# Six expert jobs in two twin pairs in place of five jobs with a big one, the second products of the two-batch jobs turned, and first steps chunk by chunk

## The chip, the cores and the metric

One Trainium2 chip, all 8 cores, one launch. Each core handles 8 of the 64 batches by itself. The metric is the device time in microseconds of the slowest core. In the text PE is TensorE, ACT ScalarE, DVE VectorE, POOL GpSimd, SP SyncE.

## The reference

Every batch `x[b]` (64 tokens by 256) goes through three two-layer blocks of width 1024: the expert that its label names, and two shared blocks. A softmax gate, worked out from the first token of each block's output, weighs the three, and `x` is added.

```python
B, S, D, F, E = (8, 512, 256, 1024, 5)
s0 = _dense(x, swi[0], swo[0]); s1 = _dense(x, swi[1], swo[1])     # relu(x @ wi) @ wo
h = jax.nn.relu(jnp.einsum('bsd,bdf->bsf', x, wi[type_label]))
eo = jnp.einsum('bsf,bfd->bsd', h, wo[type_label])
gate_in = jnp.concatenate([eo[:, 0], s0[:, 0], s1[:, 0]], axis=-1)
w = jax.nn.softmax(jax.nn.relu(gate_in @ g1) @ g2, axis=-1)[:, :, None, None]
return x + eo * w[:, 0] + s0 * w[:, 1] + s1 * w[:, 2]
```

All data is float32. The real shapes are 64 batches, S = 64, D = 256, F = 1024, 5 experts.

## The kernel before

A core has 512 tokens (8 batches of 64). D is 2 chunks of 128 and F is 8 chunks of 128; a *step* is one of the 8 chunks of F: a hidden product into one of four PSUM banks (`hid`), relu on ACT into `h_hi`, and later the second product ("project"), which is owed for some steps so that ACT and DVE have time.

Two kinds of arithmetic occur. *Plain* float32 matmuls are recorded as two passes each. *Split* products take three float32r matmuls for one: a value is cut into a high part (ACT copies it to float32r: `upper`, and relu for `h_hi`) and a low part (DVE subtracts: `lower`, `h_low`), and hi*hi + lo*hi + hi*lo is summed. A weight matrix of 1 MB (`raw`) thus costs two `upper` on ACT and two `lower` on DVE.

The order on PE is: shared block A (its first 4 steps plain, the rest split), the expert jobs, shared block B (two halves of 256 tokens, all split). The steps are numbered; block B begins with step `B0`, and `h_used`, `hid_full`, `h_hi_done`, `h_lo_done` count steps.

The labels are only known at run time, so the expert work is cut into jobs that fit any mix of labels. A job has one expert and room for a fixed number of batches (`TAKES`). DVE works out which expert each job serves (`take_first`, `take_two`, `name_rows`), POOL fetches that expert's two matrices with an indirect DMA each (`gather`), and the batches are copied into *slots* (`xs_raw`). Jobs 0 and 1 in order of running have 2 batches each and are plain; the third (`BIG`) has 4 batches and is split; the last two have one batch each and run as a *pair* (twins): their 64-token sides sit in the two halves of PE's columns, their hidden products come out turned (`hidden_pair`), are turned back by transposes (`turn_hidden`), and the second products again come out turned (`project_pair`, `turn_pair`). The second product of this pair stands inside block B: behind step `B0 + 1`, its transposes behind `B0 + 3`.

What sets the order: PE, ACT and DVE each run a list written out by hand; on ACT, `beside[s]` holds what follows the relu of step s. SP and POOL start DMAs in the order of their code, each behind the waits ahead of it. The raw buffers of a job are reused by later jobs (`raw_job`), so a gather also waits for the buffer.

```python
raw_job = [raw[4:6], raw[6:8], raw[0:2], raw[4:6], raw[0:2]]
...
beside[B0 + 1].append(drain_pair)
beside[B0 + 3].append(drain_turned)
beside[B0 + LAG].append(to_batches)
```

`to_batches` puts the expert output back into batch order; `gate_known`, on PE behind the hidden product of `B0 + 6`, needs it.

Of the kernel before, what the change touches and what calls it, by code (L numbers as in the profile page):

```python
# [28 lines left out]
P = 128  # L29
# [23 lines left out]
WIA_ENDS = (0, 1, 2, 4, 6, 8)  # L53
PLAIN_PIECE = (0, 1, 2, 2)
LAG = 4
KNOWN = 6
# [9 lines left out]
PAIR0_STEP = FC * (1 + JOBS - len(PAIR))  # L66
PAIRH = 2
B0 = PAIR0_STEP + 2 * PAIRH
STEPS = B0 + HALVES * FC

def job0(n):
    return FC * (1 + n)

def chunk_of(s):

    return (s - B0) % FC if s >= B0 else s % FC

def is_split(s):

    return s < FC or job0(BIG) <= s < job0(BIG) + FC or s >= B0

# [8 lines left out]
T_LATER = T_PART + 1  # L93
# [4 lines left out]
def constants():  # L98
# [5 lines left out]
    t[:, T_PART] = np.arange(P)  # L104
    t[:, T_LATER:] = S * np.triu(np.ones((B, B)), 1).ravel()
# [3 lines left out]
def build(nc):  # L109
# [3 lines left out]
    x_in = dram("x_in", [HALVES, DC, P, HTOK])  # L113
# [9 lines left out]
    with ctx:  # L123
# [16 lines left out]
        wiB_hi, wiB_lo = sb("wiB_hi", [P, WCOL], F32R), sb("wiB_lo", [P, WCOL], F32R)  # L140
# [4 lines left out]
        xs_raw = sb("xs_raw", [P, DC, SLOTS * S])  # L145
        xs_hi, xs_lo = sb("xs_hi", [P, DC, BIGTOK], F32R), sb("xs_lo", [P, DC, BIGTOK], F32R)
# [4 lines left out]
        e_slots = sb("e_slots", [P, DC, SLOTS * S])  # L151
# [19 lines left out]
        top, whole, job_lab = sb("top", [P, JOBS - 2 + 8]), sb("whole", [P, JOBS], I32), sb("job_lab", [P, JOBS])  # L171
# [9 lines left out]
        x_loaded = [[sem(f"x_loaded{h}{c}") for c in range(DC)] for h in range(HALVES)]  # L181
        woA_loaded = [sem("woA_loaded0"), sem("woA_loaded1")]
# [6 lines left out]
        xs_done, xs_hi_done, xs_lo_done = sem("xs_done"), sem("xs_hi_done"), sem("xs_lo_done")  # L189
# [3 lines left out]
        drained, s_drained = sem("drained"), sem("s_drained")  # L193
        pair_drained, pair_turned = sem("pair_drained"), sem("pair_turned")

        place_step, rows_named, placed, slots_cleared = sem("place_step"), sem("rows_named"), sem("placed"), sem("slots_cleared")
# [13 lines left out]
        for src, hi, lo in ((raw_A[1], wo_hi, wo_lo), (raw_job[BIG][0], wi_hi, wi_lo), (raw_job[BIG][1], wo_hi, wo_lo),  # L210
                            (raw_B[0], wiB_hi, wiB_lo), (raw_B[1], wo_hi, wo_lo)):
            PIECES += [(src, hi, lo, 0, H), (src, hi, lo, H, WCOL)]
        A_WI, A_WO, BIG_WI, BIG_WO, B_WI, B_WO = range(0, len(PIECES), 2)
        PIECE_LOADED = wiA_loaded[-2:] + woA_loaded + [w for w in (*gathered[BIG], *wB_loaded) for _ in range(2)]

# [4 lines left out]
        def tokens(n):  # L220

            o = SLOT0[RUNS[n]] * S
            return o, TAKES[RUNS[n]] * S

# [5 lines left out]
        def columns(eng, b):  # L230

            return bass.ds(eng.value_load(slot_col[0:1, bass.ds(b, 1)], min_val=0, max_val=(SLOTS - 1) * S), S)

# [13 lines left out]
        def _(sp):  # L247
# [4 lines left out]
            def load_x(half):  # L252
                sp.dma_start(x_raw[:, 0, half * HTOK:(half + 1) * HTOK], x_in[half, 0]).then_inc(x_loaded[half][0], 16)  # L253
# [718 lines left out]
```

## Time and profile before

| | us |
|---|---|
| median of 3 runs | 107.12 (95.92, 107.12, 107.36) |
| profiled execution, whole | 95.77 |
| its span, first to last instruction of the slowest core (core 2) | 94.0 |
| spans of the 8 cores | 93.1 to 94.0 |
| PE busy | 88.7 (94%) |
| DVE busy, ACT busy, POOL busy | 42.4, 42.1, 18.9 |
| read from HBM | 16.11 MB |

The three runs fall into two groups; the profiled execution is of the group of the shortest, and all stage times below are from it. Busy shares of an engine are averages over stages; the chain of work that ended last tells which engine set the end in each.

### The profile page before, as it was taken

The numbers are of one execution on the slowest core, as the hardware profiler recorded it, in microseconds if no ns is written. First come the engines' busy times: TensorE is split into PE (matmuls) and PEld (weight loads), VectorE is DVE, ScalarE is ACT, GpSimd is POOL, SyncE is SP. The second block draws the span as 40 slices with busy tenths as digits, with TensorE's granted clock in tenths as the row PEclk, the third lists the DMA queues.
The fourth block names the chain that finished last, engine by engine and source line by source line (L and its number), as shares of the span: only waits on it lengthen the run. The fifth ranks groups of instructions, "written<-read, shape, count | busy, mean of one in ns | idle before, by whom it ended". The sixth has DMA issues, their size and how long they took to land.

```text
span 94.0 us, 1665 instructions; the slowest of 8 cores (93.1 to 94.0 us)
## 1 busy us (share of the span) xinstructions
PE 88.7 (94%) x606; PEld 76.6 (82%) x606; DVE 42.4 (45%) x95; ACT 42.1 (45%) x97; POOL 18.9 (20%) x23
## 2 busy tenths in 40 slices
PE   5994999999999999999999999999999999999970
PEld 3373878888888899999999844986897999999960
DVE  0286569993200205572237800019233310589970
ACT  0502499608021379682177222286386111179400
POOL 6004740047400000066500000000000000059500
PEclk9999999999999999999999999999999999999999
DMA  2979999999789602996999993540000000000042
GB/s 53 225 172 254 323 387 352 328 296 356 206 279 310 269 14 52 387 429 166 345 258 321 307 303 157 162 174 0 0 0 0 7 0 0 0 7 0 3 144 79
DMA packets 4600, 16.74 MB, mean 178 GB/s; under 512 B 880, under 2 KB 2288, under 8 KB 3056
## 3 DMA queue, kind: packets, MB, share of 16 engines
q0 software_dynamic: 1440, 10.49, 34.6%
q1 hardware_dynamic: 2448, 5.58, 18.7%
q10 hardware_dynamic: 704, 0.57, 2.1%
q8 instruction: 5, 0.08, 0.4%
q14 instruction: 3, 0.02, 0.1%
HBM read 16.11 MB, written 0.52 MB: 177 GB/s over the span
## 4 chain that ended last, share of the span: by engine, by line
PE 88%; DMA 7%; SPq 1%; DVE 1%; issue 0%
PE hid L339 25%; PE out_bank L370 21%; PE job_bank L370 10%; PE job_bank L379 8%; PE hid L348 8%; DMA raw<-swi_in 7%; PE hid L358 6%; PE hid L424 4%; PE job_bank L445 4%; PE hid L436 1%; SPq L250 1%; PE job_bank L534 1%; PE job_bank L518 1%; DVE last L904 0%; DVE acc L909 0%; SPq L253 0%
## 5 line engine op out<-in xcount | busy, mean ns | idle before, releaser
L720 DVE SCALAR_TENSOR_TENSOR h_lo<-hid,h_hi 128x256 fp32r<-128x256 f32 (+1 forms) x32 | 15.1, 487 | 16.5 <-ACT h_hi L588 16.3
L588 ACT ACTIVATE h_hi<-hid 128x256 fp32r<-128x256 f32 (+1 forms) x32 | 13.6, 434 | 16.6 <-PE hid L339 13.3
L370 PE MATMUL out_bank<-h_hi,wo_hi 128*128 128x256 f32 (+1 forms) x40 | 13.5, 336 | 0.0
L370 PE MATMUL out_bank<-h_lo,wo_hi 128*128 128x256 f32 (+1 forms) x40 | 13.0, 326 | 0.0
L370 PE MATMUL out_bank<-h_hi,wo_lo 128*128 128x256 f32 (+1 forms) x40 | 13.0, 326 | 0.0
L726 DVE TENSOR_TENSOR wo_lo<-raw,wo_hi 128x1024 fp32r<-128x1024 f32 x6 | 7.3, 1222 | 10.8 <-ACT wo_hi L615 10.8
L286 POOL DMA_INDIRECT raw<-wi_in,row_of x5 | 5.7, 1133 | 22.9 <-PE job_bank L379 14.9
L379 PE MATMUL job_bank<-h_plain,raw 128*128 128x128 f32 x64 | 9.8, 275 | 0.0
L358 PEld LDWEIGHTS hid<-x_raw,raw 128*128 128x128 f32 x32 | 6.7, 211 | 3.7 <-DMA raw<-swi_in 2.6
L348 PE MATMUL hid<-xs_raw,raw 128*128 128x128 f32 x64 | 9.6, 275 | 0.0
L339 PE MATMUL hid<-x_hi,wiB_hi 128*128 128x256 f32 x32 | 9.5, 296 | 0.0
L358 PE MATMUL hid<-x_raw,raw 128*128 128x256 f32 x32 | 8.1, 412 | 1.2 <-DMA raw<-swi_in 1.2
L315 POOL TENSOR_TENSOR acc<-e_out,gate 128x512 f32<-128x512 f32 x1 | 1.8, 1797 | 37.1 <-DVE gate L883 37.1
L339 PE MATMUL hid<-x_lo,wiB_hi 128*128 128x256 f32 x32 | 9.0, 283 | 0.0
L339 PE MATMUL hid<-x_hi,wiB_lo 128*128 128x256 f32 x32 | 9.0, 282 | 0.0
L588 ACT ACTIVATE h_plain<-hid 128x128 f32<-128x128 f32 x16 | 4.4, 281 | 10.1 <-PE hid L348 10.0
L348 PEld LDWEIGHTS hid<-xs_raw,raw 128*128 128x128 f32 x64 | 8.6, 191 | 0.3
L379 PEld LDWEIGHTS job_bank<-h_plain,raw 128*128 128x128 f32 x64 | 8.5, 192 | 0.0
L370 PEld LDWEIGHTS out_bank<-h_hi,wo_hi 128*128 128x128 f32 x40 | 7.6, 190 | 0.9 <-issue 0.4
L370 PEld LDWEIGHTS out_bank<-h_hi,wo_lo 128*128 128x128 f32 x40 | 7.6, 190 | 0.6
L370 PEld LDWEIGHTS out_bank<-h_lo,wo_hi 128*128 128x128 f32 x40 | 7.6, 190 | 0.5
L370 PE MATMUL job_bank<-h_hi,wo_hi 128*128 128x256 f32 x24 | 7.1, 295 | 0.0
(112 smaller groups left out, 168.4 us busy)
## 6 DMA issues: line engine op xcount, KB each, us to landing
raw<-swo_in SPq DMA_DIRECT2D x2, 512.0 KB
raw<-swi_in SPq DMA_DIRECT2D x1, 1024.0 KB, 6.0
raw<-swo_in SPq DMA_DIRECT2D x1, 1024.0 KB
raw<-swi_in SPq DMA_DIRECT2D x3, 256.0 KB, 6.3
g_sb<-g_in SPq DMA_DIRECT2D x1, 768.0 KB
x_raw<-x_in SPq DMA_DIRECT2D x2, 128.0 KB, 4.7
raw<-swi_in SPq DMA_DIRECT2D x2, 128.0 KB, 3.5
x_raw<-x_in ACTq DMA_DIRECT2D x2, 128.0 KB, 3.7
```

Source lines behind the costliest of these rows:

```text
L286: pool.indirect_dma_start(raw_job[n][i][:, :], None, w, bass.IndirectOffsetOnAxis(row_of[:, RUNS[n]:RUNS[n] + 1], 0)).then_inc(gathered[n] ...
L315: pool.tensor_tensor(by_token(acc, 1), by_token(e_out, 1), gate_of(0), ALU.mult).then_inc(pool_step, 1)
L339: mm = pe.matmul(hid[s % HIDS][:, 0:n], w[:, o:o + P], x[:, c, x0:x0 + n], start=(c == 0 and i == 0), stop=(c == DC - 1 and i == 2))
L348: mm = pe.matmul(hid[s % HIDS][:, 0:n], w[:, o:o + P], x[:, c, x0:x0 + n], start=(c == 0), stop=(c == DC - 1))
L358: mm = pe.matmul(hid[f][:, half * HTOK:(half + 1) * HTOK], raw_A[0][:, o:o + P], x_raw[:, c, half * HTOK:(half + 1) * HTOK], start=(half = ...
L370: mm = pe.matmul(to[m], w[:, o:o + P], h[:, f, 0:n], start=(f == 0 and i == 0 and not (m and shared_bank)), stop=(f == FC - 1 and i == 2), ...
L379: mm = pe.matmul(to[m], w[:, o:o + P], h_plain[:, f, 0:n], start=(f == 0 and m == 0), stop=(f == FC - 1), skip_group_check=True)
L424: mm = pe.matmul(to[i * S:(i + 1) * S], xs_raw[:, c, x0:x0 + S], w[:, half, c], start=(c == 0), stop=(c == DC - 1), skip_group_check=True)
L445: mm = pe.matmul(job_bank[1][i * S:(i + 1) * S, 0:D], h_plain[:, f, i * S:(i + 1) * S], raw_job[n][1][:, f * D:(f + 1) * D], start=(f == 0 ...
L588: act.activation(to[:, chunk_of(s), 0:n], hid[s % HIDS][:, 0:n], ACT.Relu).then_inc(h_hi_done, 1)
L720: dve.scalar_tensor_tensor(out=h_lo[:, f, 0:n], in0=hid[s % HIDS][:, 0:n], scalar=0.0, in1=h_hi[:, f, 0:n].bitcast(F32), op0=ALU.max, op1= ...
L726: dve.tensor_tensor(lo[:, a:b], src[:, a:b], hi[:, a:b].bitcast(F32), ALU.subtract).then_inc(w_lo_done, 1)
```

## The change

- **Jobs.** `TAKES` becomes (2, 2, 1, 1, 1, 1): six jobs, 8 slots in place of 10. The four-batch split job is gone. There are two twin pairs, (2, 3) ahead of the two-batch jobs and (4, 5) behind them: twins, two, two, twins.
- **Second products of the two-batch jobs** were plain, with the weights held and 128 tokens passing. Now they are split and turned: `h_hi`/`h_lo` (128 tokens) are held, a row of 256 weight columns passes, so one step is 3 matmuls of 256 columns; the result is copied out (`keep_job`), transposed (`turn_job`) and drained. Their `wo` therefore needs `upper` and `lower`; job 0's goes through `wi_hi`/`wi_lo`, and the separate tiles `wiB_hi`/`wiB_lo` are gone, so block B's first matrix now waits until job 0's second product is done.
- **Steps in fours.** Four hidden products of a job, then four second products, alternating as written below (`hidden_group`, `project_group`).
- **First steps.** x comes in by chunk of D (256 KB each, both on SP) instead of by half of the tokens, the first four steps' weights are laid out by chunk, and the 16 plain matmuls of 256 columns become 8 of 512.
- **DMA order.** Gathers: `wi` of jobs 2 and 3, `wo` of 2 and 3, job 0, then 1, then `wi` of 4 and 5, then their `wo`. SP starts block B's `wi` behind job 1's `wo`, its `wo` behind job 4's, the gate's weights behind job 5's. Two raw buffers more (10).
- On DVE, six small chained operations in place of nine name the jobs (`take_twos`, `take_ones`).

```diff
-TAKES = (4, 2, 2, 1, 1)
-RUNS = (1, 2, 0, 3, 4)
+TAKES = (2, 2, 1, 1, 1, 1)
 JOBS = len(TAKES)
-SLOTS = sum(TAKES)
-SLOT0 = [0] * JOBS
-for _n, _j in enumerate(RUNS[1:]):
-    SLOT0[_j] = SLOT0[RUNS[_n]] + TAKES[RUNS[_n]]
-BIG = 2
-PAIR = (3, 4)
-PAIR0 = SLOT0[RUNS[PAIR[0]]] * S
-BIG0, BIGTOK = SLOT0[RUNS[BIG]] * S, TAKES[RUNS[BIG]] * S
+SLOT0 = [sum(TAKES[:n]) for n in range(JOBS)]
+TWOS = 2
+PAIRS = ((2, 3), (4, 5))
 SMALLTOK = 2 * S
 PLAIN = 4
-WIA_ENDS = (0, 1, 2, 4, 6, 8)
-PLAIN_PIECE = (0, 1, 2, 2)
+WIA_ENDS = (0, 1, 2, 3, 4, 6, 8)
...
-        raw = [sb(f"raw{i}", [P, WCOL]) for i in range(8)]
+        raw = [sb(f"raw{i}", [P, WCOL]) for i in range(10)]
         raw_A, raw_B = raw[0:2], raw[2:4]
-        raw_job = [raw[4:6], raw[6:8], raw[0:2], raw[4:6], raw[0:2]]
+        raw_job = [raw[8:10], raw[0:2], raw[4:6], raw[6:8], raw[4:6], raw[6:8]]
...
-            load_x(0)
-            for i in range(PLAIN_PIECE[-1] + 1):
-                load_wiA(i)
-            load_x(1)
-            for i in range(PLAIN_PIECE[-1] + 1, len(wiA_loaded)):
+            for c in range(DC):
+                sp.dma_start(x_raw[:, c], x_in[c]).then_inc(x_loaded[c], 16)
+                for i in range(2):
+                    load_wiA(2 * c + i)
+            for i in range(2 * DC, len(wiA_loaded)):
...
-            sp.wait_ge(gathered[BIG][1], 16)
-            sp.dma_start(raw_B[0][:, :], block_of(swi_in[1], 0, WCOL)).then_inc(wB_loaded[0], 16)
-            sp.dma_start(raw_B[1][:, :], block_of(swo_in[1], 0, WCOL)).then_inc(wB_loaded[1], 16)
             sp.dma_start(eye[:, :], eye_in).then_inc(eye_loaded, 16)
             sp.dma_start(fold[:, :], fold_in).then_inc(g_loaded, 16)
-            sp.wait_ge(gathered[PAIR[1]][1], 16)
+            sp.wait_ge(gathered[1][1], 16)
+            sp.dma_start(raw_B[0][:, :], block_of(swi_in[1], 0, WCOL)).then_inc(wB_loaded[0], 16)
+            sp.wait_ge(gathered[PAIRS[1][0]][1], 16)
+            sp.dma_start(raw_B[1][:, :], block_of(swo_in[1], 0, WCOL)).then_inc(wB_loaded[1], 16)
+            sp.wait_ge(gathered[PAIRS[1][1]][1], 16)
...
             pool.wait_ge(rows_named, 1)
+            for i in range(2):
+                for n in PAIRS[0]:
+                    gather(n, (i,))
             gather(0)
-            gather(1)
...
+            pool.wait_ge(hid_full, PLAIN)
+            pool.wait_ge(w_lo_done, A_WI + 2)
+            gather(1, (0,))
             pool.wait_ge(w_lo_done, A_WO + 2)
-            pool.wait_ge(hid_full, PLAIN)
-            gather(2)
-            pool.wait_ge(h_used, job0(1))
-            gather(3, (0,))
-            pool.wait_ge(w_lo_done, BIG_WO + 2)
-            gather(4, (0,))
-            gather(3, (1,))
-            gather(4, (1,))
+            gather(1, (1,))
+            pool.wait_ge(hid_full, pair0(0) + PAIRH)
+            for n in PAIRS[1]:
+                gather(n, (0,))
+            pool.wait_ge(h_used, pair0(0) + 2 * PAIRH)
+            for n in PAIRS[1]:
+                gather(n, (1,))
...
-            def hidden_half(f, half):
-                pe.wait_ge(wiA_loaded[PLAIN_PIECE[f]], 16)
-                for c in range(DC):
-                    pe.wait_ge(x_loaded[half][c], 16)
-                    o = (f * DC + c) * P
-                    mm = pe.matmul(hid[f][:, half * HTOK:(half + 1) * HTOK], raw_A[0][:, o:o + P],
-                                   x_raw[:, c, half * HTOK:(half + 1) * HTOK], start=(half == 0 and c == 0),
-                                   stop=(c == DC - 1), skip_group_check=True)
-                if half == HALVES - 1:
-                    mm.then_inc(hid_full, 1)
+            def hidden_first(c):
+                pe.wait_ge(x_loaded[c], 16)
+                for f in range(PLAIN):
+                    if f % 2 == 0:
+                        pe.wait_ge(wiA_loaded[2 * c + f // 2], 16)
+                    o = (c * PLAIN + f) * P
+                    mm = pe.matmul(hid[f][:, :], raw_A[0][:, o:o + P], x_raw[:, c], start=(c == 0), stop=(c == DC - 1))
+                    if c == DC - 1:
+                        mm.then_inc(hid_full, 1)
...
             def project_job(s, n):
-                f, (_, ntok) = s % FC, tokens(n)
-                to = [job_bank[n % 2][:, m * ntok:(m + 1) * ntok] for m in range(DC)]
-                if f == 0 and n >= 2:
-                    pe.wait_ge(drained, n - 1)
-                if n == BIG:
-                    pe.wait_ge(w_lo_done, BIG_WO + 1 + (f >= FC // 2))
-                    pe.wait_ge(h_lo_done, splits_to(s))
-                    project_split(s, to, ntok, True)
-                else:
-                    if f == 0:
-                        pe.wait_ge(gathered[n][1], 16)
-                    pe.wait_ge(h_hi_done, s + 1)
-                    project_plain(s, to, raw_job[n][1], ntok)
+                f = chunk_of(s)
+                if n == 1 and f == 0:
+                    pe.wait_ge(drained, 1)
+                pe.wait_ge(w_lo_done, (J0_WO, J1_WO)[n] + 1 + (f >= FC // 2))
+                pe.wait_ge(h_lo_done, splits_to(s))
+                w_hi, w_lo = job_wo[n]
+                for i, (h, w) in enumerate(((h_hi, w_hi), (h_lo, w_hi), (h_hi, w_lo))):
+                    mm = pe.matmul(job_bank[1 - n][:, 0:D], h[:, f, 0:SMALLTOK], w[:, f * D:(f + 1) * D], start=(f == 0 and i == 0),
+                                   stop=(f == FC - 1 and i == 2), skip_group_check=True)
+                mm.then_inc(h_used, 1)
+            def turn_job(n):
+                pe.wait_ge(eye_loaded, 16)
+                pe.wait_ge(job_kept, n + 1)
+                for m in range(DC):
+                    t = pe.transpose(job_bank[1 - n][:, D + m * P:D + (m + 1) * P], pair_out[:, m * P:(m + 1) * P], eye[:, :])
+                t.then_inc(job_turned, 1)
...
+            def hidden_group(n, g):
+                x0, ntok = tokens(n)
+                for f in range(g * TOGETHER, (g + 1) * TOGETHER):
+                    if f == 0:
+                        pe.wait_ge(gathered[n][0], 16)
+                        pe.wait_ge(xs_done, B)
+                    hidden_plain(job0(n) + f, raw_job[n][0], xs_raw, x0, ntok)
+            def project_group(n, g):
+                for f in range(g * TOGETHER, (g + 1) * TOGETHER):
+                    project_job(job0(n) + f, n)
+            while len(owed) > 1:
                 owed.pop(0)()
-            for n in range(BIG + 1):
-                x0, ntok = tokens(n)
-                for f in range(FC):
-                    s = job0(n) + f
-                    if n == BIG:
-                        if f == 0:
-                            pe.wait_ge(xs_lo_done, 1)
-                        if f % (FC // 2) == 0:
-                            pe.wait_ge(w_lo_done, BIG_WI + 1 + f // (FC // 2))
-                        hidden_split(s, wi_hi, wi_lo, xs_hi, xs_lo, 0, ntok)
-                    else:
-                        if f == 0:
-                            pe.wait_ge(gathered[n][0], 16)
-                            pe.wait_ge(xs_done, B)
-                        hidden_plain(s, raw_job[n][0], xs_raw, x0, ntok)
-                    owe(lambda s=s, n=n: project_job(s, n))
-            hidden_pair(0)
+            for half in range(PAIRH):
+                hidden_pair(0, half)
             owed.pop(0)()
-            hidden_pair(1)
-            owed.pop(0)()
-            owed.pop(0)()
-            turn_hidden(0)
-            owed.pop(0)()
-            turn_hidden(1)
+            for half in range(PAIRH):
+                turn_hidden(0, half)
+            hidden_group(0, 0)
+            for half in range(PAIRH):
+                project_pair(0, half)
+            hidden_group(0, 1)
+            turn_pair(0)
+            project_group(0, 0)
+            hidden_group(1, 0)
+            project_group(0, 1)
+            hidden_group(1, 1)
+            turn_job(0)
+            project_group(1, 0)
+            for half in range(PAIRH):
+                hidden_pair(1, half)
+            project_group(1, 1)
+            for half in range(PAIRH):
+                turn_hidden(1, half)
...
-                if s == B0 + 1:
-                    pe.wait_ge(drained, 2)
-                    for g in range(FC):
-                        project_pair(g)
-                if s == B0 + 3:
-                    turn_pair()
+                if s == B0:
+                    for i in range(PAIRH):
+                        project_pair(1, i)
+                    turn_job(1)
+                if s == B0 + 2:
+                    turn_pair(1)
...
+            last_of = [[job0(n) + (g + 1) * TOGETHER - 1 for g in range(2)] for n in range(TWOS)]
+            for k in (J0_WO, J0_WO + 1):
+                beside[last_of[0][0]].append(lambda k=k: upper(k))
+            beside[last_of[0][0]].append(lambda: drain_pair(0))
+            beside[last_of[0][1]] += [lambda: upper(J1_WO), lambda: drain_turned(0), lambda: look_up(B // 2, B // 2 + 2)]
+            beside[last_of[1][0]] += [lambda: keep_job(0), lambda: upper(J1_WO + 1), lambda: look_up(B // 2 + 2, B)]
+            beside[last_of[1][1]] += [lambda: drain_job(0), drain_A]
+            beside[pair0(1)].append(lambda: upper(B_WI))
+            beside[pair0(1) + 1] += [lambda: upper(B_WI + 1), lambda: keep_job(1)]
+            beside[B0] += [lambda: drain_job(1), lambda: drain_pair(1)]
+            beside[B0 + 1].append(lambda: upper(B_WO))
+            beside[B0 + 2] += [lambda: upper(B_WO + 1), lambda: drain_turned(1)]
...
-            steps_B(B0, B0 + KNOWN)
+            steps_B(B0, B0 + 2)
+            lower(B_WO)
+            steps_B(B0 + 2, B0 + 3)
+            lower(B_WO + 1)
+            steps_B(B0 + 3, B0 + KNOWN)
```

How the order of instructions moves, at the places that matter here. First PE, between block A and the jobs. Before, plain steps of a two-batch job (L348 hidden, L379 second product) lead into the split four-batch job (L339):

```order
L348 MATMUL hid<-xs_raw,raw 128x128 x2
L379 MATMUL job_bank<-h_plain,raw 128x128 x2
L339 MATMUL hid<-xs_hi,wi_hi 128x256
L339 MATMUL hid<-xs_lo,wi_hi 128x256
L339 MATMUL hid<-xs_hi,wi_lo 128x256
L339 MATMUL hid<-xs_hi,wi_hi 128x256
L339 MATMUL hid<-xs_lo,wi_hi 128x256
L339 MATMUL hid<-xs_hi,wi_lo 128x256
```

Now, behind the last step of block A (L370), the first pair's transposes, four hidden products of job 0, the pair's second products, four more, the pair's transposes, and the turned second products of job 0 (L390, weights `wi_hi`/`wi_lo`):

```order
L370 MATMUL out_bank<-h_hi,wo_lo 128x512
L434 MATMUL hid<-eye,pair_h 128x128 x8
L349 MATMUL hid<-xs_raw,raw 128x128 x8
L446 MATMUL job_bank<-raw,h_plain 64x256 x16
L349 MATMUL hid<-xs_raw,raw 128x128 x8
L457 MATMUL job_bank<-eye,pair_out 128x128 x2
L390 MATMUL job_bank<-wi_hi,h_hi 128x256
L390 MATMUL job_bank<-wi_hi,h_lo 128x256
L390 MATMUL job_bank<-wi_lo,h_hi 128x256
```

The four-batch job's six matmuls a step have gone, and a whole pair stands in the stretch.

POOL, the gathers behind the first four (six now), before and after:

```order
L286 DMA raw<-wi_in,row_of 128x2048 [waits hid_full,w_lo_done]
L286 DMA raw<-wo_in,row_of 128x2048
L286 DMA raw<-wi_in,row_of 128x2048 [waits h_used]
L286 DMA raw<-wi_in,row_of 128x2048 [waits w_lo_done]
L286 DMA raw<-wo_in,row_of 128x2048 x2
```

```order
L284 DMA raw<-wi_in,row_of 128x2048 [waits w_lo_done,hid_full]
L284 DMA raw<-wo_in,row_of 128x2048 [waits w_lo_done]
L284 DMA raw<-wi_in,row_of 128x2048 [waits hid_full]
L284 DMA raw<-wi_in,row_of 128x2048
L284 DMA raw<-wo_in,row_of 128x2048 [waits h_used]
L284 DMA raw<-wo_in,row_of 128x2048
```

The last two `wo` now wait for the first pair's second products (`h_used`).

ACT, from the relu of step `B0` to the one ahead of `to_batches`, before and after:

```order
L588 ACTIVATE h_hi<-hid 128x256 [waits h_used,hid_full]
L615 ACTIVATE wo_hi<-raw 128x1024 [waits h_used,woB_loaded]
L588 ACTIVATE h_hi<-hid 128x256 [waits h_used,hid_full]
L626 ACTIVATE e_slots<-job_bank 128x2x256 [waits h_used]
L631 ACTIVATE pair_out<-job_bank 128x256 [waits h_used]
L588 ACTIVATE h_hi<-hid 128x256 [waits h_used,hid_full] x2
L635 ACTIVATE e_slots<-job_bank 128x2x128 [waits pair_turned]
L588 ACTIVATE h_hi<-hid 128x256 [waits h_used,hid_full]
```

```order
L594 ACTIVATE h_hi<-hid 128x256 [waits h_used,hid_full]
L640 ACTIVATE e_slots<-job_bank 128x2x128 [waits job_turned]
L644 ACTIVATE pair_out<-job_bank 128x256 [waits h_used]
L594 ACTIVATE h_hi<-hid 128x256 [waits h_used,hid_full]
L624 ACTIVATE wo_hi<-raw 128x1024 [waits h_used,woB_loaded]
L594 ACTIVATE h_hi<-hid 128x256 [waits h_used,hid_full]
L624 ACTIVATE wo_hi<-raw 128x1024 [waits h_used,woB_loaded]
L649 ACTIVATE e_slots<-job_bank 128x2x128 [waits pair_turned]
L594 ACTIVATE h_hi<-hid 128x256 [waits h_used,hid_full] x2
```

Both pieces of block B's `wo` (L624) have moved behind the pair's second products and ahead of the pair's last drain.

## Rows read from the trace of the kernel before

**Rows 1.** The page: header, busy time, and tenths or GB/s in 40 slices

```profile
span 94.0 us, 1665 instructions; the slowest of 8 cores (93.1 to 94.0 us)
...
PE 88.7 (94%) x606; PEld 76.6 (82%) x606; DVE 42.4 (45%) x95; ACT 42.1 (45%) x97; POOL 18.9 (20%) x23
...
GB/s 53 225 172 254 323 387 352 328 296 356 206 279 310 269 14 52 387 429 166 345 258 321 307 303 157 162 174 0 0 0 0 7 0 0 0 7 0 3 144 79
```

**Rows 2.** Chain that ended last: start us, us, piece

```profile
2.12 6.34 DMA raw<-swi_in
...
8.51 5.45 PE hid L358 x24
...
13.99 4.37 PE hid L339 x18
18.36 1.36 PE out_bank L370 x6
...
42.70 0.45 PE job_bank L379 x4
43.14 0.72 PE hid L339 x6
...
49.94 0.72 PE job_bank L370 x6
...
53.53 1.87 PE hid L424 x8
...
59.80 0.44 PE hid L436 x4
...
61.39 1.43 PE hid L339 x12
62.81 3.60 PE job_bank L445 x32
...
68.05 0.22 PE job_bank L457 x2
68.27 0.72 PE hid L339 x6
...
71.86 0.57 PE job_bank L518 x8
...
91.42 0.42 DVE acc L909
```

**Rows 3.** PE timeline, 4.5 to 9.5 us: start us, us, instruction

```profile
4.57 2.70 PE L358 MATMUL hid<-x_raw,raw 128*128 128x256 f32 x8
8.51 1.35 PE L358 MATMUL hid<-x_raw,raw 128*128 128x256 f32 x5 [1.23 <-DMA raw<-swi_in]
```

**Rows 4.** Groups of instructions on PE, 5 to 6 us: count, busy us, mean ns

```profile
L358 PE MATMUL hid<-x_raw,raw 128*128 128x256 f32 x4 | 1.8, 615 | 0.0
```

**Rows 5.** Windows: us, busy time by engine, granted clock, DMA share, GB/s

```profile
0.00:8.91 8.91, 6.68 (x14) 3.77 (x15) 4.02 (x22) 1.49 (x3) 2.25 (x7) 1.00 0.75 174
8.91:24.00 15.09, 15.05 (x68) 12.42 (x67) 10.96 (x22) 9.84 (x18) 6.39 (x9) 1.00 0.99 335
...
44.00:58.00 14.00, 14.00 (x103) 11.07 (x101) 5.38 (x10) 5.39 (x12) 1.87 (x2) 1.00 0.93 293
```

**Rows 6.** SP's timeline: block B's first matrix is issued

```profile
34.71 0.33 SPq L265 DMA_DIRECT2D raw<-swi_in  x1
```

**Rows 7.** ACT's timeline

```profile
8.91 1.15 ACT L663 ACTIVATE x_hi<-x_raw 128x512 fp32r<-128x512 f32 x2 [5.24 <-DMA x_raw<-x_in]
...
63.13 1.06 ACT L615 ACTIVATE wo_hi<-raw 128x1024 fp32r<-128x1024 f32 x1
64.08 0.38 ACT L588 ACTIVATE h_hi<-hid 128x256 fp32r<-128x256 f32 x1
...
69.30 2.14 ACT L648 ACTIVATE e_out<-e_slots 128x128 f32 x8
```

**Rows 8.** DVE's timeline: both low parts of block B's second matrix

```profile
63.00 2.44 DVE L726 TENSOR_TENSOR wo_lo<-raw,wo_hi 128x1024 fp32r<-128x1024 f32 x2 [9.23 <-ACT wo_hi L615]
```

More of the change, by code:

```diff
@@ L178, in build @@
         job_bank = [bank(f"job_bank{i}") for i in range(2)]
-        x_loaded = [[sem(f"x_loaded{h}{c}") for c in range(DC)] for h in range(HALVES)]
-        woA_loaded = [sem("woA_loaded0"), sem("woA_loaded1")]
+        x_loaded, woA_loaded = [sem("x_loaded0"), sem("x_loaded1")], [sem("woA_loaded0"), sem("woA_loaded1")]
         wB_loaded = [sem("wiB_loaded"), sem("woB_loaded")]
@@ L373, in project_split @@
                 mm.then_inc(h_used, 1)
-            def project_plain(s, to, w, n):
-                f = chunk_of(s)
-                for m in range(DC):
-                    o = f * D + m * P
-                    mm = pe.matmul(to[m], w[:, o:o + P], h_plain[:, f, 0:n], start=(f == 0 and m == 0),
-                                   stop=(f == FC - 1), skip_group_check=True)
-                mm.then_inc(h_used, 1)
             def project_A(s):
@@ L469, in _ @@
                 pe.matmul(hid[HIDS - 1][:, :], ones[:, :], ones[:, 0:1].to_broadcast([P, 512]), start=True, stop=True)
-            for half in range(HALVES):
-                for f in range(PLAIN):
-                    hidden_half(f, half)
+            for c in range(DC):
+                hidden_first(c)
             for s in range(FC):
@@ L660, in _ @@
             for c in range(DC):
-                for half in range(HALVES):
-                    act.wait_ge(x_loaded[half][c], 16)
+                act.wait_ge(x_loaded[c], 16)
                 act.activation(x_hi[:, c], x_raw[:, c], ACT.Copy).then_inc(x_hi_done, 1)
@@ L700, in _ @@
             for s in range(STEPS):
[L701 to L707 removed]
+                if is_split(s):
+                    relu(s, TOK if s < FC else HTOK if s >= B0 else SMALLTOK)
+                else:
+                    p = int(s >= pair0(1))
+                    i = s - pair0(p)
+                    if i < PAIRH:
+                        keep_pair(p, i)
+                    else:
+                        relu_pair(p, i - PAIRH)
                 for fn in beside[s]:
@@ L827, in _, with group_low @@
                 h_low(s, TOK)
-            dve.wait_ge(xs_hi_done, 1)
-            dve.tensor_tensor(xs_lo[:, :, :], xs_raw[:, :, BIG0:BIG0 + BIGTOK], xs_hi[:, :, :].bitcast(F32),
-                              ALU.subtract).then_inc(xs_lo_done, 1)
-            for k in range(BIG_WI, BIG_WO + 2):
-                lower(k)
-            for f in range(FC):
-                h_low(job0(BIG) + f, BIGTOK)
-                if f == 3:
-                    lower(B_WI)
-                if f == 6:
-                    lower(B_WI + 1)
-            lower(B_WO)
-            lower(B_WO + 1)
+            def group_low(n, g):
+                for f in range(g * TOGETHER, (g + 1) * TOGETHER):
+                    h_low(job0(n) + f, SMALLTOK)
+            group_low(0, 0)
+            lower(J0_WO)
+            lower(J0_WO + 1)
+            group_low(0, 1)
+            lower(J1_WO)
+            group_low(1, 0)
+            lower(J1_WO + 1)
+            group_low(1, 1)
+            lower(B_WI)
+            lower(B_WI + 1)
             def steps_B(first, end):
```

206 lines of the change are left out of this document (96 added, 110 removed).

## The prediction

> **What bounds the kernel now.** I read the page first, then the chain of work that ended last, then windows and the timelines of single engines. The page says that PE is busy 94% of the span and no other engine more than 45% [rows 1]. The chain confirms it as a limit and not only a share: from the piece at 8.51 us until the last DVE operation at 91.42 it is PE, piece behind piece, but for gaps of some hundredths [rows 2]. So the time is: PE's start, plus the sum of its matmuls, plus a tail of DVE and the store. Every PE microsecond that goes or comes counts in full until something else is late. The granted clock is 1.00 in each window [rows 5]. DMA is the second thing to watch: it moves 335 GB/s from 8.91 to 24 us and 293 GB/s from 44 to 58 us, at shares of 0.99 and 0.93 of its time [rows 5], and is idle only around 33 to 37 us and behind 63 us [rows 1].
>
> **The sum, made against the profiled execution (span 94.0 us, whole 95.77, so 1.77 us lie around it).**
>
> *Four-batch job, removed.* A split step of 256 columns is six matmuls and takes 0.72 us, hidden or second product (the pieces at 43.14 and 49.94 [rows 2]). Eight steps of each: 16 x 0.72 = −11.5 us.
>
> *Second products of the two-batch jobs.* A plain step takes 0.45 us (the L379 piece at 42.70 [rows 2]), 16 of them 7.2 us. The new step is three float32r matmuls of 256 columns. This order of operands (hidden values held, weights passing) isn't in the trace. Nearest below and above: the split step of six at the same shape, halved, 0.36 us, and the plain step that it replaces, 0.45. I take 0.36, since shape and type are the same: 16 x 0.36 = 5.8, so −1.4 us; with 0.45 it is nothing.
>
> *A second pair, added.* Hidden products 2 x 1.87, transposes 2 x 0.44, second products 3.60, last transposes 0.22 [rows 2]: 3.74 + 0.88 + 3.60 + 0.22 = +8.4 us. Both jobs' turned outputs need two transposes each, 2 x 0.22 = +0.4 us.
>
> *The first steps.* Before, 32 passes of 256 columns; now 16 of 512: the same columns. 24 passes took 5.45 us [rows 2], 0.227 each, so all 32 take 7.3 us at that rate. The first ones were slower: four at 5 to 6 us have a mean of 615 ns [rows 4] against a step of 0.227, so PE started at the lower of its two rates, although the clock is shown as 1.00. Eight passes took 2.70 us from 4.57, 0.9 us more than at the fast rate, and then PE was idle for 1.23 us until the 256 KB piece of weights landed at 8.46 [rows 2, 3]. Now PE needs x's first chunk (256 KB) and 128 KB of weights to start, the same bytes as before (two x halves of 128 KB and one of weights), so I let it start at 4.6. One chunk's eight passes of 512 last until 4.6 + 3.6 + 0.9 = 9.1. Ahead of the second chunk 0.98 MB must have come; before, 1.09 MB had come when ACT could take up x at 8.91 [rows 7], and 174 GB/s was the mean until then [rows 5], so about 8.4 us. No idle time is left: PE is done at 9.1 + 3.6 = 12.7 instead of 13.96, −1.3 us. The bounds: nothing gained (the second chunk lands at 10.4), or −1.5 (the gap and its restart). For the split steps at 12.7, ACT must take up the weights ahead: relu of step 0 can run at 10.0, the two `upper` of 0.6 behind it, `lower` by 12 us; this is just in time.
>
> *Costs nothing.* Naming the jobs, slots for 8 batches and not 10, POOL's memset: beside PE's block A, several us ahead of their use. Job 0 and 1's `wo` cost ACT four `upper` and DVE four `lower` as the big job's weights did. Their cover is the pair's and job's PE work; DVE now also has 16 small `h_low`. Walking the lists, the tightest is the start of the second pair, which needs the low part of job 1's fifth step about 0.1 us before it is there at worst.
>
> Without waits the sum is −11.5 − 1.4 + 8.4 + 0.4 − 1.3 = −5.4 us.
>
> **What is late next.** Block B's step `B0` began at 61.39 [rows 2]. Now it begins at 61.39 − 1.3 − 11.5 − 1.4 + 8.4 + 0.2 (one job's transposes; the other's stand behind it) = 55.9 (unrounded). Behind it 3.60 + 0.22 + 0.72: step `B0 + 1` ends at 61.1, its relu (0.38 [rows 7]) at 61.5. Only then comes the first `upper` of block B's `wo` on ACT. Before, both were done before the pair's second products were. 1.06 us for it [rows 7], 1.22 for DVE's part [rows 8]: 63.8. PE's first second product of block B wants it at 55.9 + 5 x 0.72 + 3.60 + 2 x 0.22 = 63.5. **Wait 0.3 us.** On ACT follow relu, the second `upper`, the pair's last drain, two relus (64.9) and `to_batches`, 2.14 us [rows 7]: 67.0 to 67.1. The gate's known part wants it behind step `B0 + 6`, at about 66.7. **Wait 0.4 us.** Queued behind the waiting matmuls are all of PE's later ones, so both count in full: +0.7.
>
> **DMA.** Twelve gathers of 1.05 MB, both shared blocks (4.19), x (0.52) and small things: 17.4 MB must have come when ACT wants block B's `wo` at 61.5; before it were two gathers less. By 24 us 174 x 8.91 + 335 x 15.09 = 6.6 MB have come [rows 5]. The hole at 33 to 37 us closes, as the next gathers are issued before it. The 10.8 MB left take 32 us at 335 GB/s, 37 us at 293: the data ends at 56 or 61. A landing was seen 1.8 us after the stream had dried (slice ending at 32.9 in [rows 1], issue at 34.71 in [rows 6]): seen at 58 or 63. Wanted at 61.5: three us early, or 1.3 late. The expected mix (335 until 38, about 300 after it) gives 60, so I book nothing, and keep +1.3 to 2 for the range. The second pair's `wi` and `wo` are wanted at about 49.5 and 56.6 and come out at the same few tenths to either side, because their gathers wait only for the first pair (POOL at about 31.5 and 39.5 us).
>
> The Trainium skill (HBM Reference) gives two cores that share a memory domain about 358 GB/s each. The best long row here is 335 and the late one 293, so the trace stays below it. By 358 the 10.8 MB would be there at 54 us and no wait of this kind could arise; by the row of 293 it costs 1.3 us. The rows decide here.
>
> **Forecast.** 94.0 − 5.4 + 0.7 = 89.3 us of span, with 1.77 around it 91.1 us. The three runs shown have their median at 107.12, a group of two longer ones; the shortest, 95.92, stands 0.15 from the profiled execution. My numbers are for executions like these two.
>
> **Rivals.**
>
> *Weights come late, by little (chance 0.20).* The saturated late rate stays at 293 GB/s or the queue stands still between a landing and the issue that waits for it (SP's wait for job 4's `wo` and job 5's). For it: the window of 44 to 58 us was already busy 0.93 of the time at 293. Against: 335 for 15 us early. Price 1.3 to 2.2 us: 92.4 to 93.3.
>
> *The first steps give nothing (0.10).* x's two chunks are now on SP's queue alone, the weights' pieces between them; if the second chunk lands at 10.4, the 1.3 us are gone: 92.4. For it: PE waited for just this queue. Against: the bytes ahead are fewer.
>
> *It does more (0.08).* Waits in block B don't show because ACT or PE are some tenths elsewhere: 90.3.
>
> *The jobs wait at several places, or the turned product takes 0.45 a step (0.08).* +1.4 with some waits, 93.5 to 95.8.
>
> *Slower (0.04).* One mechanism: DMA becomes the limit. The point from which it decides: the saving of 4.7 us is eaten when block B's `wo` is seen 4.7 us after 61.5, at 66.2, its data at 64.4: 10.8 MB in 40.4 us, under 267 GB/s. At 256 GB/s the time is 97.7. For it: slices of 166 and 258 GB/s stand in the page; against: no long window with a full queue lay under 293.
>
> *The forecast itself:* 0.50.
>
> **How the numbers follow.** Forecast 91.1. From 90.0 (rival three, part of it) to 93.7 (rivals one and two whole): 0.80 and a little more. A measurement of this kernel can tell about 2% from no change, 93.9 us. Faster by over 2%: 0.50 + 0.20 + 0.10 + 0.08, less 0.03 for two rivals at once, = 0.85. Within 2%: 0.11. Slower by over 2%: 0.04.
>
> **What would show it.** The chain should still be PE from some 4.6 us with no idle stretch at 7 to 8.5. L390 should show 48 matmuls in steps of 0.12 us. Step `B0`'s hidden product should start at 55.9, the first project of block B should wait for `wo_lo` of DVE by some tenths, the gate's first group (L525) for `e_out` of ACT. DMA should be full from 2 to 60 us with no hole at 33 us. The forecast is wrong if PE shows waits for gathered weights or for block B's `wo` of more than 1 us, if its first steps end after 13.5 us, or if the L390 step isn't 0.36.

## Result and the profile after

The changed kernel takes 102.44 us (median of 10, 102.09 to 102.82), where the kernel before took 97.12 (10 runs, 95.70 to 107.36). The forecast was 91.1. The ratio is 1.067, interval 1.058 to 1.075, but it isn't one of like with like: in all executions of the changed kernel at least one pair of neighbouring cores runs at a granted clock (the share of TensorE's full clock that it is given) of 0.83 on average, and in the kernel before, to go by the times, in 3 of 10, which took 107 us where the others took 95.7 to 98.3. So the change is slower because such executions became the rule. Where both kernels have such a pair, the changed one is faster, 102.4 against 107.1 us.

The spans of the changed kernel show it (us and mean granted clock; cores 0 to 2 are like 3 to 5):

```profile
core 3: 99.8 us, clock 0.831
core 4: 100.3 us, clock 0.830
core 5: 100.0 us, clock 0.832
core 6: 88.5 us, clock 1.000
core 7: 89.0 us, clock 1.000
```

Six cores are at 0.83 with about 100 us, two at 1.00 with 88.5 and 89.0, where the kernel before had 93.1 to 94.0 [rows 1]. My span was 89.3. The page of the slowest core tells the same as [rows 1], PE busy nearly always and DMA full until about 60 us, but the clock is below one from the fifth slice to the end:

```profile
span 100.3 us, 1541 instructions; the slowest of 8 cores (88.5 to 100.3 us)
...
PE 95.5 (95%) x540; PEld 73.8 (74%) x540; DVE 42.3 (42%) x99; ACT 42.8 (43%) x95; POOL 19.6 (20%) x24
...
PEclk9999888888888888888888888888888888888887
...
GB/s 22 265 218 304 302 358 337 337 327 327 343 353 323 346 278 261 268 314 330 330 310 255 265 322 192 7 0 0 0 0 0 0 7 0 0 0 0 0 138 72
```

Core 0 in windows (us, busy time by engine, granted clock, DMA share, GB/s). The clock is 1.00 until 12 us and 0.81 afterwards, with PE full in both:

```profile
10.00:12.00 2.00, 2.00 (x6) 0.64 (x4) 1.31 (x3) 2.00 (x5) 1.70 (x2) 1.00 1.03 341
13.00:15.00 2.00, 2.00 (x9) 1.65 (x9) 2.00 (x4) 1.69 (x3) 1.48 (x2) 0.81 0.96 312
```

Quarter-microsecond windows give the moment: 12.25 us on core 0, 12.5 on 1, 9.5 and 9.75 on 2 and 3, 10.0 and 10.25 on 4 and 5. Cores fall in pairs, in or just behind the first steps (L360), and here they stay at 0.81 to the end. It is neither of PE's two rates (1.2 and 2.4 GHz) but 0.81 of the upper.
On core 6, which didn't fall, the chain that ended last can be laid beside [rows 2] (start us, us, piece):

```profile
1.65 4.93 DMA raw<-swi_in
6.58 0.04 issue
6.63 5.42 PE hid L360 x12
...
12.09 4.36 PE hid L340 x18
...
27.33 3.58 PE hid L422 x16
...
35.16 3.60 PE job_bank L446 x32
...
40.97 1.43 PE job_bank L390 x12
...
55.14 0.71 PE hid L340 x6
55.85 3.60 PE job_bank L446 x32
...
60.86 1.06 ACT wo_hi L624
61.92 0.02 issue
61.94 1.24 DVE wo_lo L737
63.18 0.04 issue
63.22 0.98 PE out_bank L370 x6
...
66.36 0.57 PE job_bank L525 x8
```

This is the forecast chain: first steps done at 12.05, block B at 55.1, and the one new wait, PE for DVE's low part of block B's `wo`.

### The profile page after: what moved, and what is told of

Same layout as the page of the kernel before. It is cut to its first block, busy times and chain, and to the rows that moved or that the text cites. A ratio compares the mean times of both kernels' runs of the same rounds, so it can differ in the third digit from the quotient of the medians.

```text
span 100.3 us, 1541 instructions; the slowest of 8 cores (88.5 to 100.3 us)
## 1 busy us (share of the span) xinstructions
PE 95.5 (95%) x540; PEld 73.8 (74%) x540; DVE 42.3 (42%) x99; ACT 42.8 (43%) x95; POOL 19.6 (20%) x24
## 4 chain that ended last, share of the span: by engine, by line
PE 92%; DMA 4%; DVE 1%; SPq 0%; issue 0%
PE out_bank L370 23%; PE hid L340 19%; PE hid L349 9%; PE job_bank L446 9%; PE hid L422 9%; PE hid L360 8%; PE job_bank L390 7%; DMA raw<-swi_in 4%; PE job_bank L370 3%; PE hid L434 2%; PE job_bank L541 1%; PE job_bank L399 1%; PE job_bank L525 1%; PE job_bank L457 1%; DVE last L917 0%; DVE acc L922 0%
## 5 line engine op out<-in xcount | busy, mean ns | idle before, releaser
L731 DVE SCALAR_TENSOR_TENSOR h_lo<-hid,h_hi 128x128 fp32r<-128x128 f32 (+2 forms) x40 | 16.3, 422 | 34.4 <-ACT h_hi L594 34.2
L594 ACT ACTIVATE h_hi<-hid 128x128 fp32r<-128x128 f32 (+2 forms) x40 | 15.0, 385 | 18.0 <-PE hid L340 11.1
L370 PE MATMUL out_bank<-h_hi,wo_hi 128*128 128x256 f32 (+1 forms) x40 | 14.7, 367 | 0.0
L370 PE MATMUL out_bank<-h_hi,wo_lo 128*128 128x256 f32 (+1 forms) x40 | 14.2, 356 | 0.0
L370 PE MATMUL out_bank<-h_lo,wo_hi 128*128 128x256 f32 (+1 forms) x40 | 14.2, 356 | 0.0
L340 PE MATMUL hid<-x_hi,wi_hi 128*128 128x256 f32 (+1 forms) x40 | 14.0, 349 | 0.0
L340 PE MATMUL hid<-x_hi,wi_lo 128*128 128x256 f32 (+1 forms) x40 | 13.2, 330 | 0.0
L340 PE MATMUL hid<-x_lo,wi_hi 128*128 128x256 f32 (+1 forms) x40 | 13.2, 330 | 0.0
L370 PEld LDWEIGHTS out_bank<-h_hi,wo_hi 128*128 128x128 f32 x40 | 8.7, 219 | 2.4 <-issue 1.5
L340 PEld LDWEIGHTS hid<-x_hi,wi_hi 128*128 128x128 f32 x40 | 8.8, 220 | 0.8 <-issue 0.5
L370 PEld LDWEIGHTS out_bank<-h_hi,wo_lo 128*128 128x128 f32 x40 | 8.8, 219 | 0.7
L370 PEld LDWEIGHTS out_bank<-h_lo,wo_hi 128*128 128x128 f32 x40 | 8.8, 220 | 0.7
L340 PEld LDWEIGHTS hid<-x_lo,wi_hi 128*128 128x128 f32 x40 | 8.8, 220 | 0.4
L340 PEld LDWEIGHTS hid<-x_hi,wi_lo 128*128 128x128 f32 x40 | 8.8, 220 | 0.4
L422 PE MATMUL hid<-raw,xs_raw 128*64 128x512 f32 x32 | 8.9, 705 | 0.0
L446 PE MATMUL job_bank<-raw,h_plain 128*64 128x256 f32 x64 | 8.9, 440 | 0.0
```

The lines of the kernel that those rows point to most:

```text
L340: mm = pe.matmul(hid[s % HIDS][:, 0:n], w[:, o:o + P], x[:, c, x0:x0 + n], start=(c == 0 and i == 0), stop=(c == DC - 1 and i == 2))
L370: mm = pe.matmul(to[m], w[:, o:o + P], h[:, f, 0:n], start=(f == 0 and i == 0 and not (m and shared_bank)), stop=(f == FC - 1 and i == 2), ...
L422: mm = pe.matmul(to[i * S:(i + 1) * S], xs_raw[:, c, x0:x0 + S], w[:, half, c], start=(c == 0), stop=(c == DC - 1), skip_group_check=True)
L446: mm = pe.matmul(job_bank[p][i * S:(i + 1) * S, 0:D], h_plain[:, f, i * S:(i + 1) * S], raw_job[n][1][:, f * D:(f + 1) * D], start=(f == 0 ...
L594: act.activation(h_hi[:, chunk_of(s), 0:n], hid[s % HIDS][:, 0:n], ACT.Relu).then_inc(h_hi_done, 1)
L731: dve.scalar_tensor_tensor(out=h_lo[:, f, 0:n], in0=hid[s % HIDS][:, 0:n], scalar=0.0, in1=h_hi[:, f, 0:n].bitcast(F32), op0=ALU.max, op1= ...
```

## The experiments

A "fallen pair" is a pair of cores (0 and 1, and so on) with a mean granted clock under 0.96 in one execution; each execution has four pairs, and one fallen pair is enough to make the time that of a fallen core. Chips differ much in this, so each run is read against the kernel before on the same chip. The changed kernel itself ran beside them on two chips only (e3, e15).

**Front undone, front alone** (one chip). The first steps, x loads and weight pieces of one kernel put into the other.

```diff
 # e1, in the changed kernel; e2 is the reverse, in the kernel before
-            for c in range(DC):
-                hidden_first(c)
+            for half in range(HALVES):
+                for f in range(PLAIN):
+                    hidden_half(f, half)
```

> The changed kernel with its first steps, x loads and their weights as they were before (halves of 256 columns, pieces of 256 KB). In the changed kernel's profile cores 6 and 7 run at a granted clock of 1.00 with spans of 88.5 and 89.0 us, the others at 0.83 with 100 us, the clock falling around 10 to 12.5 us, in the first steps or right behind them. Theory 1 (the new first steps, 16 passes of 512 columns without the idle time of 1.2 us, bring the clock down): with them undone the clock stays at 1.00 on all cores in most executions, span 89.8 to 90.5, whole about 92 us. Theory 2 (the whole program's denser PE work brings it down, wherever): still some cores at 0.83 in nearly every execution, whole 102 to 104 us.

> The kernel before with the new first steps, x loads and weight pieces alone. Theory 1 (the new first steps bring the clock down): at 1.00 in few executions; some cores at 0.83 with a span near 105 us, whole 105 to 107 us, a core at 1.00 about 92.7 us. Theory 2 (the rest of the change does it): mostly 1.00, span 92.7, whole 94.5 us, 1.3 less than before. Also tells what the first steps gain by themselves, forecast as 1.3 us.

Front undone: 8 of 20 pairs fell, cores without a fall 89.6 to 92.5 us, whole 103.9. Front alone: 46 of 48, whole 106.47. The kernel before: 24 of 52, whole 107.05. So the new first steps raise the falls by themselves; the rest of the change doesn't add any that can be seen. Theory 1 holds in kind; its figure of 92 us for e1 missed, because each execution still had at least one fallen pair. On this chip the kernel before had one in 12 of 13 executions too, which is why its time is no shorter than that of e2.

One pair of e2 doesn't fit the picture of a fall in the first steps. In its profiled execution core 4 was at 0.81 from 3.9 us, a microsecond ahead of its first steps, and core 5 from 6.9; both rose to 1.00 at about 30 us, with PE busy (core 4: us, PE busy, granted clock, DMA share, GB/s):

```profile
3.50:3.75 0.25, 0.25 (x2) 1.00 1.08 376
4.00:9.00 5.00, 4.63 (x9) 0.81 0.94 223
20.00:29.00 9.00, 9.00 (x40) 0.81 1.00 329
31.00:60.00 29.00, 29.00 (x223) 1.00 0.74 225
```

It counts as one of the 46. What brought it down that early no run shows.

**Control, a pause, narrow matmuls, no warm-up** (one chip, on which the kernel before had 0 of 28).

```diff
 # e4: the second chunk waits for x's low parts
+                if c:
+                    pe.wait_ge(x_lo_done, DC)
 # e5: two matmuls of 256 columns for one of 512
+                    for q in range(HALVES):
 # e6
-WARMUP = 2
+WARMUP = 0
```

> The changed kernel itself, as the control of the three beside it. With the first steps undone 8 of 20 pairs of cores fell to a granted clock of 0.81 (before 24 of 52), with the new first steps alone nearly all of 48. Both theories: most pairs fall at 9 to 12.5 us, span about 100 on them and 89 on the others, whole 102.4 us.

> The changed kernel with one wait more: PE takes up the second chunk of the first steps when both low parts of x are done (about 9.5 us), a pause of 1.1 us as the kernel before had one. Theory A (what brings the clock down is PE going on without a pause from its start): pairs at 0.81 as seldom as in the kernel before, in the other executions a whole time of about 92. Theory B (the width of 512 columns, or the bytes and work beside PE, bring it down): as often as in the control. A core that isn't slowed loses up to 1 us against the control.

> The changed kernel with each first matmul of 512 columns cut into two of 256, in the same order, with no pause. Theory A (no pause): as many pairs at 0.81 as in the control. Theory B (width of 512): as few as with the first steps undone. The columns are the same, so undisturbed cores should stay at 89 us.

> The changed kernel without the two matmuls on ones ahead of the first steps. PE then begins at 4.6 us at its lower rate and rises later. Theory A (the time without pause at the start counts): fewer pairs fall, or they fall later by some us; undisturbed cores are 1 to 3 us slower. If only the load from 9 us on counts, as many pairs as in the control.

Control 13 of 16, 102.70 us. Pause 10 of 16, 104.19. Narrow 17 of 24, 102.76. So neither the lost pause nor the width is the cause by itself (10 against 13 of 16 is no clear difference, and 0 of 28 is far from both). On cores 1 and 5 of the run with the pause the clock even fell while their PE stood idle (core 1: us, PE busy, granted clock, DMA share, GB/s):

```profile
9.75:10.00 0.25, 0.00 (x0) 1.00 0.66 262
10.25:10.50 0.25, 0.00 (x0) 0.81 0.88 328
```

Without warm-up 0 of 16 and 93.84 us, ratio to the kernel before 0.975 (0.971 to 0.979). PE then goes at its lower rate for longer: its first steps end at 13.6 to 14.8 us, in the control at 12.2 to 13.2.

**One warm-up, warm-up on zeros, and no warm-up in two other kernels** (one chip, before 2 of 28).

```diff
 # e7 (and e12, on another chip)
-WARMUP = 2
+WARMUP = 1
 # e8 the kernel before, e10 the changed kernel with the old first steps
-WARMUP = 2
+WARMUP = 0
 # e9
-                pe.matmul(hid[HIDS - 1][:, :], ones[:, :], ones[:, 0:1].to_broadcast([P, 512]), ...
+                pe.matmul(hid[HIDS - 1][:, :], zeros[:, :], zeros[:, 0:1].to_broadcast([P, 512]), ...
```

> The changed kernel with one matmul on ones ahead of the first steps in place of two. With two, 13 of 16 pairs of cores fell to a granted clock of 0.81 and the time was 102.7 us; with none, 0 of 16 and 93.84 us. Theory C (what counts is how long PE has run at its upper rate when the rest of the kernel sets in, which follows from how early it starts): with one, PE rises later than with two, so fewer pairs fall; undisturbed cores lie between 89 and 91 us. Theory D (any warm-up does it): as with two.

> The kernel before without its two matmuls on ones. Theory C: no pair falls, in any execution; the spans grow from 94 by 1 to 2 us through the lower rate at the start, whole 97 us in all runs, where the kernel before itself is at 96 in some and 107 in others. If the warm-up matters only with the new first steps, falls are as frequent as in the kernel before.

> The changed kernel with its two warm-up matmuls on a tile of zeros in place of ones: the same instructions at the same times, less switching in the array. Theory C (timing of PE's rise counts): 13 of 16 pairs at 0.81 as in the control, 102.7 us. Theory E (what the warm-up matmuls draw counts): clearly fewer.

> The changed kernel with the old first steps and without warm-up. Theory C: no pair falls. Tells what the new first steps are worth when PE starts at its lower rate: 0 to 1.3 us more than 93.8 us.

One warm-up: 0 of 16, 93.64 us, ratio 0.971 (0.958 to 0.983). The kernel before without: 0 of 16, 98.38. Old first steps without: 0 of 16, 95.01. Zeros: 12 of 24, 102.51, so pairs fall with ones and with zeros in the warm-up; whether as often is open, as the changed kernel itself didn't run on this chip. In e8 the count tells little, since only 2 of 28 fell with the warm-up. With the warm-up left out both times, the new first steps are worth 95.01 − 93.84 = 1.2 us across two chips.

**Four warm-ups, and one again** (a chip on which the kernel before had 30 of 44).

> The changed kernel with four matmuls on ones ahead of the first steps, so PE has no pause from 1 us on and rises to its upper rate while it still works on ones. Theory C (how early PE has risen decides): nearly all pairs fall to 0.81, and earlier than the 9.5 to 11 us of the control if it is the time since the rise, at the same 9.5 to 11 us if it is the load that sets in then. An undisturbed core ends at 88 to 90 us, so a whole time of about 103.

> The changed kernel with one warm-up matmul again, in more rounds, to see whether any pair falls: none did in 4 runs (16 pairs). Theory C: none again, whole 93 to 94 us, ratio to undisturbed runs of the kernel before 0.97.

Four: 16 of 16, 104.29. One: 14 of 32, 103.91, so theory C's "none" missed: one warm-up leaves fewer fallen pairs than the kernel before has on this chip, but each of the eight executions had one. With four, PE is at its upper rate from between 5.0 and 7.0 us on while it still works on ones, for 0.5 to 1.5 us, and no core fell there; x's first steps began at 6.5 to 7.5 us and the falls came at 11.0 to 12.0. Core 4 of that run (us, PE busy, granted clock, DMA share, GB/s):

```profile
10.00:11.00 1.00, 1.00 (x4) 1.00 1.01 346
11.75:13.00 1.25, 1.25 (x4) 0.81 1.10 311
```

**Ones in place of x and the weights** (a chip with 12 of 28 before, with its own control).

```diff
 # e13
-                    mm = pe.matmul(hid[f][:, :], raw_A[0][:, o:o + P], x_raw[:, c], start=(c == 0), stop=(c == DC - 1))
+                    mm = pe.matmul(hid[f][:, :], ones[:, :], ones[:, 0:1].to_broadcast([P, 512]), start=(c == 0), stop=(c == DC - 1))
```

> The changed kernel with its 16 first passes on the tile of ones in place of x and the weights (this part of the hidden product is left out), at the same times and of the same shape. [...] Theory G (what the matmuls are fed with doesn't count, only that PE runs): as many as in the control, at 9.5 to 12.5 us.

> The changed kernel without warm-up again, beside the control on one chip, since chips differ: on one chip 0 of 28 pairs of the kernel before fell, on another 30 of 44. [...] A run without a fall lies at 93.8 us.

> The changed kernel itself, as the control of the two beside it: 13 of 16 pairs fell on one chip, 35 of 56 on another; falls from 9.5 to 12.5 us, whole 102.5 us.

Ones: 0 of 16, and 91.47 us. This kernel leaves out the real hidden products of block A's first four steps, so its output is wrong and its time only tells about the clock. Control: 12 of 16, 102.72, where the kernel before took 107.22 on this chip. No warm-up: 10 of 24, 104.09, so leaving out the warm-up doesn't prevent falls on every chip. The run on ones tells most. Its first steps stand at the same times, in the same number (PE's timeline on core 4 of e13, then of the control e15):

```profile
4.57 7.59 PE L360 MATMUL hid<-ones 128*128 128x512 f32 x16
12.20 0.47 PE L340 MATMUL hid<-x_hi,wi_hi 128*128 128x512 f32 x1
```

```profile
4.77 7.71 PE L360 MATMUL hid<-x_raw,raw 128*128 128x512 f32 x16
12.26 0.52 PE L340 MATMUL hid<-x_hi,wi_hi 128*128 128x512 f32 x1
```

The same cores in windows, e13 and then e15:

```profile
10.25:11.50 1.25, 1.25 (x4) 1.00 0.98 364
```

```profile
10.25:11.50 1.25, 1.25 (x4) 0.81 1.00 352
```

PE is as busy in one as in the other; until then only what the plain float32 matmuls of the first steps are fed with, and what ACT and DVE make of their results, differs. A limiter that depends on the data, as the Trainium skill describes it (same page and part), would do this. The rest of the kernel then runs for 76 us at a clock of 1.00, on real data but for the second products of those four steps. So in these four executions neither its split work nor the plain hidden products of the jobs brought the clock down. That they can't is not shown.

**Two plain steps in place of four** (before 24 of 44 on the first chip, 33 of 44 on the second). The six other steps of block A are split; e17 and e18 have one warm-up matmul in place of two in addition.

```diff
-PLAIN = 4
-WIA_ENDS = (0, 1, 2, 3, 4, 6, 8)
+PLAIN = 2
+WIA_ENDS = (0, 1, 2, 4, 6, 8)
...
-        PIECES = [(raw_A[0], wi_hi, wi_lo, H, H + Q), (raw_A[0], wi_hi, wi_lo, H + Q, WCOL)]
+        PIECES = [(raw_A[0], wi_hi, wi_lo, q * Q, (q + 1) * Q) for q in (1, 2, 3)]
...
+            upper(A_WI)
             for s in range(STEPS):
```

> The changed kernel with two plain first steps in place of four, the six others of block A split; their weights get a third pair of high and low parts. Plain float32 work on real data at the upper rate then lasts from about 6.2 to 9.1 us, 2.9 us, under the 3.5 us ahead of every fall seen. [...] PE's sum: two plain steps of 1.81 us are replaced by split ones of 1.36, 0.9 us less, but the third step waits for low parts until about 10.1, a wait of 1 us, so undisturbed cores at 89 to 90 us, whole 91 to 92 us. If split float32r steps on real data bring a fall just as well, as many pairs as with four plain steps (40 of 56, 13 of 16, 12 of 16).

> The same with one warm-up matmul in place of two: almost no plain work at the upper rate. [...] If falls come here as well, it isn't the plain steps alone.

> Two plain first steps and one warm-up matmul again, in more rounds, to count falls: 1 of 16 pairs fell, where 24 of 44 of the kernel before did on the same chip. [...]

e16: 1 of 24 pairs. Five of six executions took 92.1 to 94.0 us, more than the 91 to 92 expected: in the profiled one (93.74) core 3's PE waited 1.97 us for low parts and then ran at 0.50, its lower rate, for some 3 us, and the others of 93.6 to 94.0 have a core of 91.7 to 92.0 us with a mean clock of 0.98 as well. e17: 1 of 16, three of four executions at 92.4 to 92.9. e18: 3 of 28, four of seven at 92.2 to 92.7. In the profiled executions of e17 and e18 PE is at its upper rate for only the last 0.7 to 2.3 us of the plain first steps, and still 4 of 44 pairs fell in these runs; by e17's expectation that says it isn't the plain steps alone. No profiled execution of the three has a fall, so where these came isn't known. Median of e18 92.68 against 107.50 for the kernel before on that chip, where all 11 executions had a fallen pair. The spans of e18's profiled execution:

```profile
core 2: 89.6 us, clock 1.000
core 3: 90.7 us, clock 0.994
core 4: 89.4 us, clock 1.000
```

This version beats the kernel before, by the rarer falls (4 of 44 pairs in e17 and e18, where the kernel before had 57 of 88) and by 3 to 4 us without one (92.2 to 92.9 against about 96). The changed kernel didn't run on these two chips; in its three sets of runs elsewhere 60 of 88 pairs fell and it took 102.4 to 102.7.

## Why the prediction was wrong

**The bound.** Right: PE is the chain, before and after.

**The step that failed** is in the first part: "The granted clock is 1.00 in each window", carried over to the changed kernel without a term for it, and with it the sentence that my numbers are for executions like the undisturbed ones. The changed kernel has none. The one thing in my sum that looked like pure gain, the new first steps, 1.3 us earlier, raised the falls from 24 of 52 pairs to 46 of 48 when it was put alone into the kernel before (e2). On the chip of e3 the kernel before had none in 28, the changed one 13 in 16. The term that I put at nothing measures 11 us: a fallen core takes about 100.2 us against 89 in the control e3. With it the sum is 89.3 + 11 + 1.77 = 102.1, where 102.44 was measured. The median of 107.12 stood in the table before me with two of three runs at 107; I set it aside in one sentence where it was worth a rival.

**The sum** holds where the clock doesn't fall: spans of 88.5 and 89.0 on cores 6 and 7, against 89.3. Its whole time of 91.1 has no run of the changed kernel beside it, since none was without a fallen pair; e13, which differs from it by the ones, took 91.47. By its terms:
- Turned second product: 12 matmuls in 1.43 us, 0.36 a step, as taken.
- A pair: 3.58 for the hidden products, 3.60 for the second ones, against 3.74 and 3.60.
- First steps: done at 12.05 on core 6, against 12.7. Their worth is 1.2 us in e10 against e6, both without warm-up and on two chips (forecast 1.3).
- Step `B0` at 55.1 against 55.9.
- Wait for block B's `wo_lo`: the low part is there at 63.18, forecast 63.8, and PE waited about 0.3 us for it, as forecast.
- Wait of the gate's known part for `to_batches`: forecast 0.4, not to be seen in the chain; the copies ran to 66.0 and L525 began at 66.36.

**DMA** came in time, as booked: on core 6 338 GB/s from 8.91 to 24 us, 334 until 38 and 318 from 44 to 58, where [rows 5] had 293; no wait for a weight is in its chain behind the first steps. SP issued block B's `wo` at 51.96. The Trainium skill (HBM Reference, Specifications (TRN2)) gives about 358 GB/s for each of two cores that stream together; the trace again stays below it, and nothing here hung on the difference.

**The rivals.** All were about PE waiting for something. The chance of 0.04 for slower lay on DMA. None was the clock.

**What stays open.** The same kernel falls in 0 of 28 pairs on one chip and in 33 of 44 on another, and I can't say what differs between them. The first steps shift the odds, but which part of them does is open: the pause and the width are out by themselves, the order by chunks and the loads of x and the weights were not tried singly. Nor does a rule come out of what a core's own PE did: pairs fell in the plain first steps on real data and just behind them, two cores fell with their PE idle (e4), one pair was at 0.81 before or early in its first steps (e2), and other cores ran the same steps at 1.00. The limiter as the cause is what the Trainium skill says (the page and part cited above); e13 fits it, and no run here proves it.

## What to carry to other kernels

Where the runs of a kernel lie in two groups far apart, the clock is part of the forecast: look for what the change does to TensorE in the stretch where it falls, and give it a rival with its price. A start that saves 1.3 us of matmuls can cost 11 when it makes such falls more frequent. Two plain first steps in place of four, with split ones instead, kept 3 to 4 us of the 4.7 forecast here and left few falls. And count fallen core pairs, with a control on the same chip, since medians of few runs mix two quantities: how long an execution takes, and how often the clock falls.

## What the runs showed of the hardware

- The clock fell by pairs of cores to 0.81, in the profiled executions between 9 and 14.5 us, and stayed there to the end. The one exception is e2's cores 4 and 5, at 0.81 from 3.9 and 6.9 us on and back at 1.00 from 30 us on. A matmul of 512 columns in the split steps takes 0.26 us at 0.81 and 0.23 at 1.00.
- With ones in place of real data in the first steps 0 of 16 pairs fell, in the control on the same chip 12 of 16.
- How often pairs fall differs from chip to chip, for the kernel before from 0 of 28 pairs to 33 of 44.
- After a wait of 1.97 us PE fell to its lower rate (granted clock 0.50 from 12.5 to 15.9 us, e16, core 3). That core's span is 91.8 us, those of the others 89.2 to 90.5.
